# Down projection by pairs of output tiles with seven products of sums; gate and up continue partial results in PSUM

**Profiler page.** One profiled execution on the slowest core, in us unless ns is written; L12 is line 12 of the kernel. 1 busy time (PEld: TensorE's weight loads), 2 busy tenths in 40 slices (PEclk: granted clock), 3 DMA queues, 4 the chain that ended last, 5 costly groups with the idle time before them and its releaser, 6 DMA issues.

```text
span 2783.0 us, 41646 instructions; the slowest of 8 cores (2771.2 to 2783.0 us)
## 1 busy us (share of the span) xinstructions
PE 2713.1 (97%) x14225; PEld 1300.0 (47%) x14400; DVE 1452.1 (52%) x2687; ACT 922.4 (33%) x1022; POOL 323.8 (12%) x382
## 2 busy tenths in 40 slices
PE   5999999999999999999999999999999999999999
PEld 2555555555554444444444444444444444444444
DVE  3677776666664001676667642223766677642222
ACT  3444443333332123444444410001444444420000
POOL 1222223222231000000000000000000000000000
PEclk9999999999999999999999999999999999999999
DMA  9511117511304443555555579988445444558885
GB/s 190 115 44 59 48 48 118 99 38 56 107 8 87 118 116 97 85 85 90 91 85 85 89 119 170 171 186 155 80 89 91 88 82 88 91 105 160 163 162 121
DMA packets 75837, 283.85 MB, mean 102 GB/s; under 512 B 8816, under 2 KB 17136, under 8 KB 57072
## 3 DMA queue, kind: packets, MB, share of 16 engines
q0 software_dynamic: 27792, 172.04, 37.7%
q1 hardware_dynamic: 47840, 109.13, 14.2%
HBM read 409.14 MB, written 44.04 MB: 163 GB/s over the span
## 4 chain that ended last, share of the span: by engine, by line
PE 89%; DMA 4%; DVE 3%; issue 2%; ACT 1%; DVEq 0%; POOL 0%; ACTq 0%; SPq 0%; POOLq 0%
PE pb L636 38%; PE pb L669 20%; PE pb L447 19%; PE pb L568 8%; DMA wsl<-wv 2%; DVE bnst L679 1%; DMA wdb<-wd 1%; DMA raw<-wgu 1%; PE pb L510 1%; PE pb L481 1%; DMA ein_x<-xT 1%; PE pb L458 0%; PE pb L490 0%; DVE kb L734 0%; ACT qkT L992 0%
## 5 line engine op out<-in xcount | busy, mean ns | idle before, releaser
L447 PE MATMUL pb<-wsl,xnT 128*128 128x512 bf16 x2976 | 684.0, 382 | 17.6 <-DMA wsl<-wq 5.1
L897 DVE TENSOR_TENSOR gset<-pb,gset 128x512 f32<-128x512 f32 x616 | 423.6, 688 | 376.0 <-PE pb L636 345.0
L669 PE MATMUL pb<-gu,wdb 128*128 128x512 bf16 x2758 | 608.0, 380 | 7.8 <-DVE wdb L913 4.7
L447 PEld LDWEIGHTS pb<-wsl,xnT 128*128 128x128 f16 x3072 | 293.0, 98 | 336.3 <-issue 22.0
L669 PEld LDWEIGHTS pb<-gu,wdb 128*128 128x128 bf16 x2816 | 276.1, 98 | 339.7 <-issue 9.9
L636 PE MATMUL pb<-xnT,wsum 128*128 128x512 f16 x1408 | 332.6, 379 | 0.0
L1052 ACT ACTIVATE raw<-raw,nzero 128x4096 f16<-128x4096 f16 x88 | 325.4, 3698 | 18.4 <-DMA raw<-wgu 18.4
L636 PE MATMUL pb<-xnT,raw 128*128 128x512 f16 x1408 | 319.6, 380 | 4.3 <-ACT raw L1052 4.3
L636 PE MATMUL pb<-xt,raw 128*128 128x512 f16 x1408 | 318.2, 379 | 0.0
L957 DVE TENSOR_TENSOR eg<-eg,ein_s 128x512 f32<-128x512 f32 x64 | 44.3, 692 | 410.3 <-ACT eg L1108 381.4
L1108 ACT ACTIVATE eg<-pb,sd_sb 128x512 f32<-128x512 f32 x64 | 43.8, 687 | 572.7 <-PE pb L669 572.7
(11 more groups left out here) (104 smaller groups left out, 2267.7 us busy)
## 6 DMA issues: line engine op xcount, KB each, us to landing
raw<-wgu POOLq DMA_DIRECT2D x88, 1024.0 KB, 9.3
wdb<-wd POOLq DMA_DIRECT2D x64, 704.0 KB, 10.8
xb<-x SPq DMA_DIRECT2D x16, 1024.0 KB, 6.3
s_sp<-sst SPq DMA_DIRECT2D x16, 1024.0 KB, 7.9
ein_s<-s_sp SPq DMA_DIRECT2D x64, 256.0 KB, 9.7
ein_x<-xT SPq DMA_DIRECT2D x64, 256.0 KB, 10.1
yT<-eg SPq DMA_DIRECT2D x64, 256.0 KB, 8.8
wsl<-wk POOLq DMA_DIRECT2D x8, 1024.0 KB, 16.4
```

Of the source, the lines that this page charges most:

```text
L447: mm = e.matmul(pb[i][:], xcols(k, c), wsl[slot][:, k * 512:(k + 1) * 512], start=(k == 0), stop=(k == KT - 1))
L669: mm = e.matmul(pb[e_slot(n) % 8][:], wdb[dt % 2][:, k * 128:(k + 1) * 128], gu[:, a:a + 512], start=(k == 0), stop=(k == FKT - 1))
L897: e.tensor_tensor(etiles(m)[new][:], prod(m, p)[:], etiles(m)[i][:], ALU.add).then_inc(signal, 1)
```

**Timings so far.**

| what | value |
|---|---|
| time, median of 3 runs | 2785.84 us |
| profiled execution, span of its slowest core | 2783.0 us |
| spans of the 8 cores in it | 2771.2 to 2783.0 us |
| PE busy | 2713.1 us, 97% |
| DVE busy | 1452.1 us, 52% |
| ACT busy | 922.4 us, 33% |
| mean DMA rate | 102 GB/s |
| chain that ended last | PE 89%, DMA 4%, DVE 3%, issue 2% |

**Reference program.**

```python
xn = layernorm(x)                                   # x: 8 x 2048 x 2048, one batch entry per core
s  = linear_attention(xn, Wq, Wk, Wv, Wg, bg, Wo, bo)
W  = lambda wq, scale: (wq - 128.0) * scale[:, None]   # wq: int32 in 0..255
gate = silu(xn @ W(wq_gate, s_gate).T)              # 2048 -> 5632
up   = xn @ W(wq_up, s_up).T
g    = silu((gate * up) @ W(wq_down, s_down).T)     # 5632 -> 2048
y    = x + s * g
```

**Modification.** Down goes by pairs of output row tiles. Each pair's weights come in two slices (11 of each half's 22 contraction tiles), so that a pair is a 2 by 2 by 2 block problem: two row tiles, two 512-column tiles, two halves of the contraction. The first pair of a half is plain (176 matmuls). The other seven come from seven products of sums, 11 matmuls for each slice, 154 for a pair. VectorE makes the sums of `gu` (once for each half, during the plain pair) and of the weights (four for each slice), and adds the products. ScalarE now takes the zero point off the down weights, VectorE off the gate and up weights. In gate and up, products 6, 7 and 4 are accumulated in the bank of product 1, and product 3 in that of product 5, after the value reached so far has been copied or read; three copies to SBUF are on ScalarE. The order of the products is new, and products of the next step are put between. The second half's copy of xn is loaded to a place of its own, near the end of the first half's down.

```diff
+                def down_weights(tp, s):
+                    for a in (0, 1) if s < 2 * NP - 1 else (1, 0):
+                        c = a * 2 * KQ * 128
+                        e.dma_start(wdr[s % 2][:, c:c + 2 * KQ * 128], wd_h[s // 2, s % 2, :, c:c + 2 * KQ * 128]
+                                    ).then_inc(wd_in[s % 2][a], 16)
...
+                    e.wait_ge(p3_mm, (tp + 1) * NB)
+                    down_weights(tp, 1)
+                    for s in range(2, 2 * NP):
+                        if s < 4:
+                            e.wait_ge(plain_mm, tp * 8 + 4 * (s - 1))
+                        else:
+                            e.wait_ge(d_mm[4], sliced(tp, s - 2))
+                            e.wait_ge(dsum_ve, 4 * sliced(tp, s - 2))
+                        down_weights(tp, s)
...
+                def p6(m):
+                    e.wait_ge(e1_act, m + 1)
+                    e.wait_ge(prep_ve, 4 * m + 2)
+                    if m % NB == 0:
+                        e.wait_ge(xt_ve, m // NB * 4 + 2)
+                    product(bank_a(m), wsum[m % 2], 0, xt[m // NB], 4096, 512, False).then_inc(p6_mm, 1)
+
+                def p7(m):
+                    e.wait_ge(u2_act, m + 1)
+                    e.wait_ge(prep_ve, 4 * m + 3)
+                    if m % NB == 0:
+                        e.wait_ge(xt_ve, m // NB * 4 + 3)
+                    product(bank_a(m), wsum[m % 2], 1024, xr[m // NB], 512, LH, False).then_inc(p7_mm, 1)
+
+                def p4(m):
+                    e.wait_ge(u3_act, m + 1)
+                    if m % NB == 0:
+                        e.wait_ge(xt_ve, m // NB * 4 + 4)
+                    product(bank_a(m), raw(m), 3072, xt[m // NB], 8192, 512, False).then_inc(p4_mm, 1)
...
+                def p3(m):
+                    e.wait_ge(prep_ve, 4 * m + 4)
+                    e.wait_ge(c22_ve, m + 1)
+                    product(bank_c(m), wsum[m % 2], 2048, xr[m // NB], 8 * LH + 512, LH, False).then_inc(p3_mm, 1)
+
+                def part(tp, d, p, wt, a, x, b, step, first, last):
+                    bank = down_bank(tp, down_slot(d, p))
+                    for k in range(KQ):
+                        mm = e.matmul(bank[:], wt[:, a + k * 128:a + (k + 1) * 128],
+                                      x[:, b + k * step:b + k * step + 512],
+                                      start=(first and k == 0), stop=(last and k == KQ - 1))
+                    return mm
...
+                def down_product(tp, d, s, p):
+                    w, first, last = wdr[s % 2], s % 2 == 0, s % 2 == 1
+                    h = s % 2 * KQ
+                    if first:
+                        bank_free(tp, d, p)
+                    if p == 1:
+                        e.wait_ge(wz_act, zeroed(tp, s, 0))
+                        mm = part(tp, d, 1, w, 0, gu, h * LH, LH, first, last)
+                    if p == 2:
+                        mm = part(tp, d, 2, w, KQ * 128, gu, (22 + h) * LH, LH, first, last)
+                    if p == 5:
+                        e.wait_ge(dsum_ve, 4 * sliced(tp, s) - 3)
...
+                    if p == 7:
+                        e.wait_ge(dsum_ve, 4 * sliced(tp, s) - 1)
+                        if d == 1:
+                            e.wait_ge(t_ve, tp * 8 + s % 2 * 4 + 4)
...
-                            if i == 0 and k in (0, FKT - 2):
-                                e.wait_ge(gu12, (tp + 1) * NB // 2 - (k == 0))
-                            a = k * LH + i % 2 * 512
-                            mm = e.matmul(pb[e_slot(n) % 8][:], wdb[dt % 2][:, k * 128:(k + 1) * 128],
-                                          gu[:, a:a + 512], start=(k == 0), stop=(k == FKT - 1))
-                        mm.then_inc(down_mm, 1)
...
+                    p4(m0)
+                    p3(m0)
+                    for m in range(m0 + 1, m0 + NB):
+                        if m > m0 + 1:
+                            p5(m)
+                        p6(m)
+                        p2(m)
+                        p7(m)
+                        if m < m0 + NB - 1:
+                            p1(m + 1)
+                        p4(m)
+                        p3(m)
+                    for s in range(2):
+                        e.wait_ge(gu12, tp * 22 + 21 + s)
+                        for r, (a, j) in enumerate(PLAIN):
+                            e.wait_ge(wz_act, zeroed(tp, s, a))
+                            if s == 0:
+                                bank_free(tp, 0, (a, j))
+                            for b in range(2):
+                                mm = part(tp, 0, (a, j), wdr[s], (2 * a + b) * KQ * 128, gu,
+                                          (b * 22 + s * KQ) * LH + j * 512, LH, s == 0 and b == 0, s == 1 and b == 1)
+                            mm.then_inc(plain_mm, 1)
+                    for d in range(1, NP - 1):
+                        for s in (2 * d, 2 * d + 1):
+                            for p in (1, 2, 5, 4, 6, 7, 3):
+                                down_product(tp, d, s, p)
+                    for p, s in ((5, 14), (4, 14), (5, 15), (4, 15), (6, 14), (6, 15), (7, 14), (7, 15),
+                                 (3, 14), (3, 15), (1, 14), (1, 15), (2, 14), (2, 15)):
+                        down_product(tp, NP - 1, s, p)

...
+                def zero_point(m):
+                    e.wait_ge(raw_in[m % NB % 3], 16 * (m // NB * ((NB + 2 - m % NB % 3) // 3) + m % NB // 3 + 1))
+                    e.tensor_scalar(out=raw(m)[:], in0=raw(m)[:], scalar1=128.0, scalar2=None, op0=ALU.subtract
+                                    ).then_inc(zero_ve, 1)
...
+                def tile_sum(tp, s, i):
+
+                    t1, t2, t4 = (t_part(k, s) for k in range(3))
+                    out, a, b = ((t1, gu_part(s, 0, 1), gu_part(s, 0, 0)), (t2, gu_part(s, 1, 1), t1),
+                                 (t4, gu_part(s, 1, 0), t2),
+                                 (gu_part(s, 0, 1), gu_part(s, 1, 1), gu_part(s, 0, 1)))[i]
...
+                def weight_sum(tp, s, i):
+
+                    w, c, n = wdr[s % 2], KQ * 128, 4 * sliced(tp, s) - 4
+                    a11, a12, a21, a22 = (w[:, k * c:(k + 1) * c] for k in range(4))
+                    s2, s3, s4 = (sum_tile(s, r)[:] for r in range(3))
+                    out, x, y, op = ((a21, a21, a22, ALU.add), (s2, a21, a11, ALU.subtract),
+                                     (s3, a22, s2, ALU.subtract), (s4, a12, s2, ALU.subtract))[i]
...
+                def combine(tp, d, n, t, p, kept):
+
+                    e.wait_ge(d_mm[p], sliced(tp, 2 * d + 1))
+                    e.tensor_tensor(eg[t][:], down_bank(tp, down_slot(d, p))[:], eg[kept][:], ALU.add
+                                    ).then_inc(out_ve, 1)
+
+                def add_s_x(n):
+
+                    t = eg[eg_of(n)]
+                    e.wait_ge(silu_act, n + 1)
+                    e.wait_ge(es_in[n % 2], 16 * (n // 2 + 1))
+                    e.tensor_tensor(t[:], t[:], ein_s[n % 2][:], ALU.mult).then_inc(mul_ve, 1)
+                    e.wait_ge(ex_in[n % 2], 16 * (n // 2 + 1))
+                    e.wait_ge(mul_ve, n + 1)
...
+                    for s, i in ((0, 0), (0, 1), (0, 2), (0, 3), (1, 0), (1, 1), (1, 2)):
+                        tile_sum(tp, s, i)
+                    add_s_x(n0)
+                    tile_sum(tp, 1, 3)
+                    add_s_x(n0 + 1)
+                    for i in range(4):
+                        weight_sum(tp, 2, i)
+                    add_s_x(n0 + 2)
+                    add_s_x(n0 + 3)
+                    for d in range(1, NP - 1):
+                        n, v = n0 + 4 * d, added(tp, d)
+                        for i in range(4):
+                            weight_sum(tp, 2 * d + 1, i)
+
+                        stored(1, tp, d)
...
+                        combine(tp, d, n, 1, 2, 0)
+                        for i in range(4):
+                            weight_sum(tp, 2 * d + 2, i)
+                        add_s_x(n)
+                        e.wait_ge(out_ve, v + 1)
+                        combine(tp, d, n, 0, 6, 0)
...
+                        stored(3, tp, d)
+                        combine(tp, d, n, 3, 5, 2)
...
+                        add_s_x(n + 2)
+                        add_s_x(n + 3)
+
+                    d, n, v = NP - 1, n0 + 28, added(tp, NP - 1)
+                    for i in range(4):
+                        weight_sum(tp, 15, i)
...
+                        x_sum(1, 0)
+                        zero_point(NB)
+                        sum1(NB)
...
+                    add_s_x(n)
+                    if tp == 0:
+                        x_sum(1, 2)
+                    add_s_x(n + 1)
+                    if tp == 0:
+                        x_sum(1, 3)
+                    add_s_x(n + 2)
+                    combine(tp, d, n, 1, 2, 1)
+                    if tp == 0:
+                        sum2(NB)
+                    add_s_x(n + 3)
+                    if tp == 0:
```

(106 more changed lines are left out.)

497 lines of the change are left out of this document (301 added, 196 removed).

**Estimate beforehand.** TensorE was taken as the bound: -66.5 us for matmuls, +5 at the end, +8 between halves, +2 starting gate and up's new order, -5 for down's starting wait, +6 for queues: -50 us, 2736 us, range 2716 to 2778 us.

**Effect.** The edit cost 1.1% of the run time.

| | before | after |
|---|---|---|
| executions compared | 2785.76, 2785.84 us | 2815.52, 2822.41 us |
| after / before | | 1.0112, 95% interval 1.0073 to 1.0152 |
| spans of the 8 cores in the profiled execution | 2771.2 to 2783.0 us | 2770.2 to 2813.6 us |
| TensorE's waits in the two down stages, by core | 0 to 4.7 us | 34.7 to 72.1 us, mean 50.2 |

The kernel became 1.1% slower. This document leaves out executions in which the cores of a die were held at a lower clock, and where an experiment had no other, its text names the cores or the stage that are compared.

The account below looks back on a forecast made before the run.

Parts of the forecast that it names:

- The matmuls that go, 66.5 us: Down on TensorE: matmuls fall from 2816 to 2508; the 308 that go, at 0.216 us each, save 66.5 us.
- Nothing for the partial results that gate and up continue in PSUM: Gate and up: another product of 1.7 us covers each copy between two products of one bank, so no cost counted.
- 8 us at the start of the second gate and up stage: Between the halves: the next step's sums stand behind down's last outputs on VectorE, about 8 us over the present 4.3 us.
- 5 us at the end: End of the kernel: the last pair's four outputs wait for s and x loads asked for two ahead, estimated 5 us.
- 6 us for fuller DMA queues: An allowance of 6 us more because the DMA queues would be fuller.
- nothing for VectorE's sums: VectorE's sums fit, as it is busy 350 of 510 us in gate and up, 69 of 295 us in down.
- The strongest way to slower: Down: fuller queues make bunched s and x loads, ahead of weight sums, take twice 9.7 us; near 2808 us; slower 0.08.
- 12 stalls of 6 us: Down, in the strongest way to slower: each of the 12 middle pairs could stall by 6 us.

**Why the prediction was wrong.**

It forecast 2736 us, within a range of 2716 to 2778 us, and the kernel took 2815.52 and 2822.41 us. The direction was wrong.

- **The matmuls that go, 66.5 us.** Right. TensorE's weight loads fell by 308, and at full clock eleven matmuls follow each other in 2.37 us, 0.216 us each. On the slowest cores the rest of the sum is +71.7 us for waits, +19.6 for what TensorE was busy longer than that, mostly at the lower clock in down, and +6.3 at the end, against a difference of 30.6 us in span.
- **Nothing for the partial results that gate and up continue in PSUM.** Right to within 2 us: on core 4, the slowest after the change, the first gate and up stage took 533.5 us from its first matmul to down's first, 531.8 before.
- **8 us at the start of the second gate and up stage, 5 us at the end.** Right in size on the slowest core: on core 4 the second gate and up stage took 541.8 us against 532.9 (on the others it grew by 8.8 to 16.3 us), and the time from the last matmul to the end rose from 5.2 to 11.5 us between the two slowest cores.
- **6 us for fuller DMA queues, and nothing for VectorE's sums.** This is the step that failed. The sums were said to fit because VectorE was busy for 69 of 295 us in down; that they would stand in program order behind operations that wait for transfers was given no price among these terms. TensorE waits 71.9 us in down on the slowest core (50.2 in the mean of the cores), 51.6 us of it for the first weight sum, and after the waits its matmuls run at the lower clock, most of 19.6 us more. The queues' share was also the wrong measure. It did not rise (0.83 and 0.79 of their time in the two down stages, 0.90 and 0.80 before), because the stage grew with the waits: share times length, an estimate, is about 280 us in the first down stage before and after, while the 1254 matmuls of that stage now take only 271 us. The forecast took only the second stage's 0.80. Nor did most transfers get slower: in the median s tiles, x tiles and stores land after 7.6, 10.3 and 5.7 us instead of 9.7, 10.1 and 8.8; only the weights take longer, 12.8 instead of 10.8 us. The forecast asked whether the transfers would get slower; it should have asked how late a transfer may be before TensorE notices.
- **The strongest way to slower.** It named bunched loads of s and x ahead of the weight sums, and 2808 us. The mechanism was there, but it was thought to need loads twice as long. Loads of the old length were enough, because two other transfers stand in the same line: the store that must land before the next pair's copy, and the weights. That its 12 stalls of 6 us come to 72 us, as the measured waits do, is luck. Its chance of 0.08 stands for slower by over 2%; the measured 1.1% is within 2%, to which it gave 0.54, but outside its range.

**The main cause of the measured outcome:** in the plain down the outputs came evenly, 44 matmuls or 9.5 us apart, s and x tiles were asked for two outputs ahead, and the next weights' zero point, which VectorE took off behind an output, was needed only an output later; TensorE waited for it 0 to 4.7 us. With seven products the weights of the next slice must pass through ScalarE, and for four of the products through VectorE too, before they can be multiplied, and that work stands in program order behind outputs and a copy that wait for loads and stores of 5 to 30 us. Transfers that land about as late as ever thus stop TensorE for 34.7 to 72.1 us, that is from half to a little over all of what the 308 saved matmuls give. Three numbers show it. With 44% of down's weights not loaded and nothing else changed, so that the transfers land sooner, the waits fell to a mean of 15.8 us and the ratio from 1.0112 to 0.9912 (0.989 to 0.9933). With all bytes moved, but the copy put into a tile that was stored early in the pair before and the weight sums ahead of the late outputs, the waits halved to 25.7 us and the ratio was 1.0012 (0.9985 to 1.0039). And the first of these two edits gave 1.0055 alone, the second 1.0127: untying one link lets the next one bind. So both sides count, how late the transfers land and what stands behind them; the first number alone would also fit weights that land too late in any order, and only the second, with all bytes moved, shows the order's share, about half of the waits.

The waits cost more than their length. On the slowest core the granted clock of the first down stage was 0.92 instead of 0.99. After 8.96 us of idle time 21 matmuls took 6.99 us, where 22 had taken 4.91 us, and right after a wait of 10.91 us matmuls ran at about half their pace. The Trainium skill, TensorE: Matmul & The Clock Gate, section HAM oscillation — how this bites in real kernels, describes a kernel that pays for DMA waits twice, by the wait and by running at half clock behind it; this case agrees, with 71.7 us of added waits and 19.6 us of longer matmuls, some 16 of them in down.

What stays open: how much of the 25.7 us that are left after both edits is weights that land too late in any order. 20.3 us of it lie in the first down stage, where the transfers need about as much time as the matmuls, which speaks for the queues. An experiment that took away the waits for s and x delayed the stores instead. One that combined both edits with half the weights had 3.4 us of waits in the first down stage of four cores, where the edits alone had 13.0 to 28.7, which is a hint the same way; but it is one execution whose time could not be compared.

**What to carry to other kernels.**

Before a change puts work between a transfer and the engine that sets the time, write down for each transfer when it can be asked for at the earliest, when its result is needed, and what stands ahead of that work on the engines between, and compare the difference with the longest landing times of the trace (here 22 to 31 us for the four kinds of transfer), not with the median (here 6 to 13 us). Judge the queues by the time that their bytes need against the time that the stage is meant to take, not by their share in a stage that has grown with the waits. Work that the busiest engine needs soon does not belong behind work that waits for a transfer on an engine that runs in program order. When one such link is untied and the time stays, look for the next: here one of two edits took back 0.6% alone and the other nothing, and together they took back 1%.

**What was not expected of the hardware.**

Median landing times hide what matters: x tiles landed after 10.3 us in the median and 30.9 us at most, and in the kernel before, which did not mind, after 10.1 and 28.2 us. And the cores of one chip differ: with the same program and data sizes, cores 3 and 7 waited 35 and 38 us in down and ended at 2770 and 2771 us, core 4 waited 72 us and ended at 2814 us, while before the change the cores had lain within 12 us.
